# A graph layer on one core: the second product in one level of Strassen's form, with the segment scan and the sort laid out anew

## The edit

Two row tiles of a pair by the two halves of the hidden layer make a 2 by 2 operand, and the two halves of the hidden layer by the two output halves make the weights. One level of Strassen's form replaces the eight block products by seven. A group's second product becomes 14 slots (two pairs of row tiles, seven products each) of 6 blocks by 3 matmuls with 384 columns, in place of 4 by 12 by 6. VectorE and ScalarE make the seven row operands (three blocks, four sums) in high and low parts per pair of hidden tiles, through one float32 buffer (`hid`); the seven weight operands are made once, in the first group. VectorE adds the products into the output in 14 pieces of 384 columns in place of 4 of 768. The seven-product operands take the memory of the former scratch area, so the scan over the edges is done online in 10 pieces of 250 edges, three pairs of feature blocks each, with carried values, spread over the groups in 21 stages. The edges are sorted by indirect writes to DRAM and no longer by matmuls with one-hot matrices.

```diff
...
+    SLOT = ((0, 0, 0, True), (1, 1, 1, True), (3, 6, 0, False), (6, 3, 2, True), (4, 4, 0, False), (5, 2, 2, False),
+            (2, 5, 0, False))
+    READ_OUT = (-7, -5, 1, -1, 3, 4, 5)
...
+            def weight_sums(i):
+                b = ebuf[:, 2 * D * (i % 2):2 * D * (i % 2 + 1)].rearrange("p (s h n) -> p s h n", s=2, h=2)
+                pool.wait_ge(w2b_low, i + 1)
+                pool.tensor_tensor(b[:, 0, 0, :], b[:, 0, 1, :], b[:, 0, 0, :], ALU.subtract).then_inc(w2t_ready, 1)
+                pool.wait_ge(w2t_ready, 4 * i + 1)
+                pool.tensor_tensor(b[:, 0, 1, :], b[:, 1, 1, :], b[:, 0, 1, :], ALU.subtract).then_inc(w2t_ready, 1)
+                pool.wait_ge(w2t_ready, 4 * i + 2)
+                pool.tensor_tensor(b[:, 1, 1, :], b[:, 1, 1, :], b[:, 0, 0, :], ALU.subtract).then_inc(w2t_ready, 1)
+                pool.wait_ge(w2t_ready, 4 * i + 3)
...
+            for j in range(ET):
+                pool.indirect_dma_start(sorted_dram, bass.IndirectOffsetOnAxis(ap=pos_i[0:R, j:j + 1], axis=0), pair_i[0:R, j, :],
+                                        None, bounds_check=bound_e, oob_is_err=False).then_inc(edges_put, 16)
...
+                for i in range(MH):
+                    for half in range(2):
+                        m, j = i + MH * half, 2 * i + half
+                        o = (ps1[0], ps1[1], pq, pc)[j % 4]
+                        wait(pe, relu_done, MC * g + j - 3)
+                        if j == 2:
+                            wait(pe, fin_step, 2 * SLOTS * g)
...
+            def second_product(g, slot):
+                q, s = slot // SLOTS, slot % SLOTS
+                rows, weights, bank, begins = SLOT[s]
+                o = (pa[q], pq, pc)[bank]
+                wait(pe, fin_step, 2 * SLOTS * g + SLOTS * q + READ_OUT[s])
+                for m in range(MH):
+                    if slot == 0:
+                        wait(pe, opa_ready, MH * g + m + 1)
+                        if isinstance(g, int) and g == 0:
+                            pe.wait_ge(w2_ready, m + 1)
+                    if slot == 2:
+                        wait(pe, op_ready, MH * g + m + 1)
+                    rows_h, rows_l = (ops_all[:, at:at + P] for at in (((7 * i + rows) * MH + m) * PW + R * q for i in range(2)))
+                    pe.matmul(o[:, 0:HALF], rows_h, w2c[:, 0, weights, m, :], start=(begins and m == 0), stop=False, skip_group_check=True)
+                    pe.matmul(o[:, 0:HALF], rows_h, w2c[:, 1, weights, m, :], start=False, stop=False, skip_group_check=True)
+                    mm = pe.matmul(o[:, 0:HALF], rows_l, w2c[:, 0, weights, m, :], start=False, stop=(m == MH - 1), skip_group_check=True)
+                mm.then_inc(mm2_done, 1)
...
+            def hidden(g, i):
+                for half in range(2):
+                    m = i + MH * half
+                    wait(act, mm1_done, MC * g + 2 * i + half + 1)
+                    wait(act, op_ready, MH * g + i)
+                    act.activation(hid[:, half, :, :].rearrange("p r (q n) -> p r q n", q=2),
+                                   (ps1[0], ps1[1], pq, pc)[(2 * i + half) % 4][:, 0:GW].rearrange("p (q r n) -> p r q n", q=2, r=2), ACT.Relu,
+                                   scale=vcol[:, 13, m:m + 1], bias=vcol[:, 14, m:m + 1]).then_inc(relu_done, 1)
+                wait(act, relu_done, MC * g + 2 * i + 2)
+                act.activation(ops[:, 0, 0:2, i, 0:PW], hid[:, :, 0, :], ACT.Copy).then_inc(opa_high, 1)
+                act.activation(ops[:, 0, 2, i, 0:PW], hid[:, 1, 1, :], ACT.Copy).then_inc(opa_high, 1)
+            def sums_high(g, i):
+                wait(act, s_step, 4 * (MH * g + i + 1))
+                act.activation(ops[:, 0, 3:7, i, 0:PW], hid[:, :, :, :].rearrange("p h r n -> p (h r) n"),
+                               ACT.Copy).then_inc(ops_high, 1)
...
+            def exponents(e, i):
+                wait(act, scan_step, SCAN_STEPS * (THIRDS * e + i) + SCAN_EXP)
+                act.activation(row_ac, row_ac, ACT.Exp).then_inc(scan_exp, 1)
...
-            def hidden_low(g, m):
-                wait(dve, ah_ready, MC * g + m + 1)
-                dve.tensor_tensor(al[:, m, 0:GW], ps1[m % 2][:, 0:GW], ah[:, m, 0:GW], ALU.subtract).then_inc(al_ready, 1)
-
...
+            def block_low(g, i):
+                h = hid[:, :, :, :]
+                wait(dve, opa_high, 2 * (MH * g + i) + 1)
+                dve.tensor_tensor(ops[:, 1, 0:2, i, 0:PW], h[:, :, 0, :], ops[:, 0, 0:2, i, 0:PW], ALU.subtract)
+                wait(dve, opa_high, 2 * (MH * g + i) + 2)
+                dve.tensor_tensor(ops[:, 1, 2, i, 0:PW], h[:, 1, 1, :], ops[:, 0, 2, i, 0:PW], ALU.subtract).then_inc(opa_ready, 1)
+                dve.tensor_tensor(h[:, 1, 1, :], h[:, 0, 1, :], h[:, 1, 1, :], ALU.add).then_inc(s_step, 1)
+                dve.tensor_tensor(h[:, 0, 1, :], h[:, 0, 0, :], h[:, 0, 1, :], ALU.subtract).then_inc(s_step, 1)
+                wait(dve, s_step, 4 * (MH * g + i) + 1)
+                dve.tensor_tensor(h[:, 0, 0, :], h[:, 1, 1, :], h[:, 0, 0, :], ALU.subtract).then_inc(s_step, 1)
+                wait(dve, s_step, 4 * (MH * g + i) + 3)
+                dve.tensor_tensor(h[:, 1, 0, :], h[:, 1, 0, :], h[:, 0, 0, :], ALU.subtract).then_inc(s_step, 1)
+            def sums_low(g, i):
+                wait(dve, ops_high, MH * g + i + 1)
+                dve.tensor_tensor(ops[:, 1, 3:7, i, 0:PW], hid[:, :, :, :].rearrange("p h r n -> p (h r) n"),
+                                  ops[:, 0, 3:7, i, 0:PW], ALU.subtract).then_inc(op_ready, 1)
+            def finish(g, slot):
...
+                cols = base[:, 2 * q + t, HALF * half:HALF * (half + 1)]
+                dve.scalar_tensor_tensor(cols, (pa[q], pq, pc)[SLOT[s][2]][:, 0:HALF], scol[:, 3:4], cols, ALU.mult, ALU.add).then_inc(fin_step, 1)
...
+            def w2_blocks(i):
+                dve.wait_ge(in_w2part[i % 2], 32 * (i // 2 + 1))
+                for s in range(2):
+                    ins = dve.tensor_scalar(part(i)[:, D * s:D * (s + 1)], part(i)[:, D * s:D * (s + 1)],
+                                            v_w2[:, i + MH * s:i + MH * s + 1], None, ALU.mult)
+                ins.then_inc(w2b_scaled, 1)
...
+            def scan_max(e, i):
+                two = slice(2 * i, 2 * i + 2)
+                if i == 0:
+                    wait(dve, cut_in, 16 * (e + 1))
+                dve.tensor_copy(row_b[:, :, 0], carry[:, 0, two])
+                scan(e, i, 1, dve.tensor_scalar(row_a, msg[:, two, :], tcol[:, 0:1], None, ALU.mult))
+                for c in range(2):
+                    ins = dve.tensor_tensor_scan(row_b[:, c, 1:PW + 1], cutp[:, 0:PW], row_a[:, c, :], carry[:, 0, 2 * i + c:2 * i + c + 1],
+                                                 ALU.add, ALU.max)
+                scan(e, i, 2, ins)
+            def scan_shift(e, i):
+                two = slice(2 * i, 2 * i + 2)
+                dve.tensor_copy(carry[:, 0, two], row_b[:, :, PW])
+                dve.tensor_tensor(row_a, row_a, row_b[:, :, 1:PW + 1], ALU.subtract)
+                scan(e, i, 3, dve.tensor_tensor(row_c, row_b[:, :, 0:PW], spread(cutp[:, 0:PW], [P, 2, PW], 1), ALU.add))
+                scan(e, i, 4, dve.tensor_tensor(row_c, row_c, row_b[:, :, 1:PW + 1], ALU.subtract))
+            def scan_sums(e, i):
+                two = slice(2 * i, 2 * i + 2)
+                wait(dve, scan_exp, THIRDS * e + i + 1)
+                for c in range(2):
+                    ins = dve.tensor_tensor_scan(row_b[:, c, 1:PW + 1], row_c[:, c, :], row_a[:, c, :], carry[:, 1, 2 * i + c:2 * i + c + 1],
+                                                 ALU.mult, ALU.add)
+                scan(e, i, 5, ins)
+                dve.tensor_copy(carry[:, 1, two], row_b[:, :, PW])
+                scan(e, i, 6, dve.tensor_tensor(row_a, row_a, msg[:, two, :], ALU.mult))
+            def scan_weighted(e, i):
+                two = slice(2 * i, 2 * i + 2)
+                for c in range(2):
+                    ins = dve.tensor_tensor_scan(msg[:, 2 * i + c, :], row_c[:, c, :], row_a[:, c, :], carry[:, 2, 2 * i + c:2 * i + c + 1],
+                                                 ALU.mult, ALU.add)
+                scan(e, i, 7, ins)
+                dve.tensor_copy(carry[:, 2, two], msg[:, two, PW - 1])
+                scan(e, i, 8, dve.tensor_scalar(row_b[:, :, 1:PW + 1], row_b[:, :, 1:PW + 1], EPS_SUM, None, ALU.add))
+            def scan_reciprocal(e, i, c):
+                ins = dve.reciprocal(row_b[:, c, 1:PW + 1], row_b[:, c, 1:PW + 1])
+                if c == 1:
+                    scan(e, i, 9, ins)
+            def scan_quotient(e, i):
+                two = slice(2 * i, 2 * i + 2)
+                scan(e, i, 10, dve.tensor_tensor(msg[:, two, :], msg[:, two, :], row_b[:, :, 1:PW + 1], ALU.mult))
+                dve.scalar_tensor_tensor(msg[:, two, :], spread(cutp[:, 1:PW + 1], [P, 2, PW], 1), -1.0 / FAR, msg[:, two, :],
```

(176 more changed lines are left out.)

913 lines of the change are left out of this document (408 added, 505 removed).

## What the kernel has to compute

```python
h = jnp.maximum(_layernorm(x, axis=-1), 0.0)
# layer on h, with src, dst the ends of the edges
msg = jax.nn.relu(h[src]) + EPS_MSG
alpha = segment_softmax(msg * t, dst, N)
agg = jax.ops.segment_sum(msg * alpha, dst, num_segments=N)
z = (agg + h) @ W1 + b1
z = (z - bn_mean) * jax.lax.rsqrt(bn_var + EPS_BN) * bn_gamma + bn_beta
z = jax.nn.relu(z)
z = z @ W2 + b2
return x + (h + z)
```

## Where the time went without the edit

| quantity | value |
|---|---|
| measured time, median of 3 | 2127.26 us (2126.12 to 2129.47) |
| span of the profiled execution | 2124.0 us |
| TensorE matmul busy | 2015.5 us (95%) |
| VectorE busy | 955.9 us (45%) |
| ScalarE busy | 537.8 us (25%) |
| GpSimd busy | 671.6 us (32%) |
| TensorE's share of the chain that ended last | 70% (VectorE 22%) |
| TensorE's largest waits: first product for the low part; transposes for VectorE | 30.5 us; 28.5 us |

### One profiled run, no edit

One profiled execution on the slowest core, in us unless ns is written; L12 is line 12 of the kernel. 1 busy time (PEld: TensorE's weight loads), 2 busy tenths in 40 slices (PEclk: granted clock), 3 DMA queues, 4 the chain that ended last, 5 costly groups with the idle time before them and its releaser, 6 DMA issues.

```text
span 2124.0 us, 27637 instructions
## 1 busy us (share of the span) xinstructions
PE 2015.5 (95%) x10965; PEld 1117.2 (53%) x10967; DVE 955.9 (45%) x1152; ACT 537.8 (25%) x738; POOL 671.6 (32%) x798
## 2 busy tenths in 40 slices
PE   6589999999999999999999999999999999999997
PEld 5244555755555555645454545454545555554644
DVE  5768565231313232329494949494942313222210
ACT  1441303041413222231313131414130313223130
POOL 1733222243333333332423232323232232223100
PEclk9999999899999999999999999999999999999999
DMA  2301010112030312110202021111122021110000
GB/s 102 137 30 61 8 52 8 37 45 93 33 110 15 102 41 76 65 47 30 77 29 77 33 74 37 70 37 70 37 75 80 7 87 36 51 58 29 22 8 30
DMA packets 27663, 112.57 MB, mean 53 GB/s; under 512 B 4342, under 2 KB 12082, under 8 KB 25954
## 3 DMA queue, kind: packets, MB, share of 16 engines
q0 software_dynamic: 14400, 70.05, 9.8%
q1 hardware_dynamic: 13214, 41.86, 5.3%
HBM read 65.81 MB, written 46.82 MB: 53 GB/s over the span
## 4 chain that ended last, share of the span: by engine, by line
PE 70%; DVE 22%; issue 4%; ACT 2%; POOL 2%; DMA 1%; DVEq 0%; ACTq 0%; POOLq 0%
PE ps L526 13%; PE ps L527 13%; PE ps L528 13%; PE ps L546 4%; PE ps L549 4%; PE ps L548 4%; PE ps L547 4%; PE ps L550 4%; PE ps L551 4%; DVE arena L1003 4%; DVE arena L997 2%; DVE arena L998 2%; DVE arena L988 2%; DVE arena L987 2%; PE pst L496 1%
## 5 line engine op out<-in xcount | busy, mean ns | idle before, releaser
L526 PE MATMUL ps<-xth,w1h 128*128 128x500 f16 x1440 | 546.3, 379 | 30.5 <-DVE al L862 30.5
L527 PE MATMUL ps<-xtl,w1h 128*128 128x500 f16 x1440 | 543.4, 377 | 0.0
L528 PE MATMUL ps<-xth,w1l 128*128 128x500 f16 x1440 | 542.6, 377 | 0.0
L653 ACT ACTIVATE ps<-ps,vcol 128x500 f32<-128x500 f32 x240 | 177.8, 741 | 1223.1 <-PE ps L528 1223.1
L862 DVE TENSOR_TENSOR al<-ps,ah 128x500 f16<-128x500 f32 x240 | 162.1, 678 | 625.5 <-ACT ah L656 625.4
L546 PE MATMUL ps<-w,ah 128*128 128x384 f16 x960 | 315.9, 329 | 2.7 <-DVE base L868 2.7
L548 PE MATMUL ps<-w,ah 128*128 128x384 f16 x960 | 315.8, 329 | 0.0
L547 PE MATMUL ps<-w,ah 128*128 128x384 f16 x960 | 315.8, 329 | 0.0
L549 PE MATMUL ps<-w,ah 128*128 128x384 f16 x960 | 315.7, 329 | 0.0
L550 PE MATMUL ps<-w,al 128*128 128x384 f16 x960 | 315.4, 329 | 0.0
L551 PE MATMUL ps<-w,al 128*128 128x384 f16 x960 | 314.7, 328 | 0.0
(11 more groups left out here) (204 smaller groups left out, 1821.3 us busy)
## 6 DMA issues: line engine op xcount, KB each, us to landing
agg_scratch<-arena SPq DMA_DIRECT2D x30, 250.0 KB, 2.1
arena<-agg_scratch SPq DMA_DIRECT2D x6, 1250.0 KB, 5.3
agg_scratch<-arena SPq DMA_DIRECT2D x6, 1250.0 KB, 4.4
arena<-agg_scratch SPq DMA_DIRECT2D x5, 1500.0 KB, 7.7
w<-L_gnn_W_dram SPq DMA_DIRECT2D x6, 768.0 KB, 8.2
arena<-L_gnn_W_dram SPq DMA_DIRECT2D x3, 1536.0 KB, 10.0
out_dram<-base,idx_s POOLq DMA_INDIRECT x80, 3.1
arena<-dst_dram SPq DMA_DIRECT2D x1, 1220.7 KB
```

The costliest lines, as they stand in the source:

```text
L526: pe.matmul(ps1[m % 2][:, 0:GW], w1h[:, k, col], xth[:, k, :], start=(k == 0), stop=False)
L527: pe.matmul(ps1[m % 2][:, 0:GW], w1h[:, k, col], xtl[:, k, :], start=False, stop=False)
L528: mm = pe.matmul(ps1[m % 2][:, 0:GW], w1l[:, k, col], xth[:, k, :], start=False, stop=(k == KC - 1))
L653: act.activation(ps1[m % 2][:, 0:GW], ps1[m % 2][:, 0:GW], ACT.Relu, scale=vcol[:, 13, m:m + 1], bias=vcol[:, 14, m:m + 1]).then_inc(act_d ...
```

## Forecast, written ahead of the run

The prediction took TensorE to bound the steady groups: 2127 - 116 - 20 - 40 + 90 + 25 + 10 gives 2076 us, stated as 2080 us, with a range of 2025 to 2140 us.

## On the chip

The kernel now needs 7.4% more time.

The kernel takes 2285.37 us (median of 4 runs, 2280.62 to 2287.42) against 2127.42 us for the kernel before; the ratio is 1.0736 with a 95% interval of 1.0718 to 1.0754.

What follows compares the result with a forecast made beforehand.

Steps and rivals of the forecast that it cites:

- The strongest way to the other side: Every group: a chain per pair of 8.5 us, not 7.2 us, adds some 5 us of waiting; kernel near 2170 us, slower.
- The matmuls removed: Second product: 252 of 288 matmuls per group remain, saving 5.8 us per group, 116 us in all, nearly all on the path.
- a further gain of about 40 us: Old scan and edge stages: TensorE's waits there go, about 40 us.
- The chain per pair: Relus, copies and VectorE passes per pair of hidden tiles, through one buffer: 7.2 us, just under TensorE's 7.6 us.
- Plain groups should stay bound by TensorE: Groups without a scan: the 7.2 us chain per pair stays under TensorE's 7.6 us, so TensorE still sets their time.
- The groups with a scan: Ten groups: scan stages and statistics stretch a pair to 9 to 11 us; TensorE loses about 9 us each, 90 us.
- The first group: Head of the kernel: making seven weight operands through VectorE, ScalarE and GpSimd in turn adds about 25 us.
- The sort: Its one-hot matmuls go, about 20 us gained; its counting and the larger maximum pass add about 10 us.

## Looking back

### Why the prediction was wrong

It said 2080 us with a range of 2025 to 2140 us, and gave faster a chance of 0.82. Measured were 2285.4 us, slower. The strongest way to the other side that it named, a chain of 8.5 us per pair of hidden tiles in every group, isn't what happened; the pair's chain was sized well.

**The main cause.** The seven products were paid for with work on VectorE, and VectorE stood in TensorE's way wherever it had anything else to do. Matmul busy time fell by 101.8 us, TensorE's idle time rose by 263.5 us. The largest share is the scan over the edges, cut into pieces and placed in ten groups: with the first third of each piece, between the pairs of hidden tiles, cut to 4 of 250 columns, the kernel took 2194.7 us instead of 2285.4 us; with the part in the second product's slots cut, 2231.3 us. With GpSimd's additions cut it took 2204.8 us, with one weight part made in place of six 2238.9 us, and with all four cuts (two weight parts) 2039.3 us, below the 2127 us of before. These runs show where the time goes, and not that the seven products would win without the scan: the kernel before scans the edges too, and was not run without that.

**The matmuls removed: right per matmul, wrong in how many count.** The prediction took 5.8 us off each of 20 groups, 116 us, "nearly all on the path". With 36 matmuls per group left out of the kernel before and nothing else changed, edge groups fell from 97.5 to 91.7 us and tail groups from 95.0 to 89.2 us, which is that size. But the five groups filled with the old scan stayed at 105.8 us, and the whole gained 67.5 us. So the step fails already in the kernel before: it counts a saving on TensorE in stretches where VectorE sets the end; the old waits in those stretches were in the profile, and were credited as a further gain of about 40 us.

**The chain per pair: right.** The estimate was that the relus, copies and VectorE passes of one pair of hidden tiles, in turn through one buffer, take 7.2 us, just under the 7.6 us of TensorE. In a tail group, after the first pair, ScalarE's relus of neighbouring pairs stand 7.0 to 7.3 us apart, except for one pair with 10.8 us.

**"Plain groups should stay bound by TensorE": wrong, and this mechanism wasn't in the sum.** A tail group came out at 93.5 us and not near 89 us. In that one slow pair two of VectorE's passes took 2.03 and 2.02 us in place of 0.41 us, while GpSimd added rows for 3.89 us. Before, the low part was taken from a tile in PSUM: 70 of its 240 passes ran beside one of the same additions of GpSimd, and none of the 240 took over 0.68 us. The new passes have both inputs in SBUF. With GpSimd's additions cut to 8 of 768 columns, their means fell from 592 and 504 ns to 411 ns, tail groups to 90.9 us, and the kernel by 80.6 us.
The Trainium skill, on its page "SBUF — State Buffer", section "Who interferes with whom", says that a VectorE instruction with two SBUF inputs contends with a GpSimd instruction that reads SBUF, and that the port pair the two share is an exclusive lock, where issue order decides who blocks. The trace agrees: 2.03 us beside an addition, 0.41 us without.

**The groups with a scan: the mechanism was right, and its term is the one that failed most.** The prediction had a pair with scan stages behind it at 9 to 11 us, and it was 9.3 to 11.7 us. It drew from that a loss of 9 us per group, 90 us in ten. Measured are waits of 17.1 us in a group of 112.9 us: 12.2 us for the operands, 2.9 us for the edge rows, 2.0 us for output additions. With the first third of the scan cut, the first fell from 12.2 to 3.6 us and the others stayed; with the part in the slots cut, the first stayed at 12.1 us and most of the others went. So both places cost, by two different waits, and the sum had only the first. At full clock TensorE's work in such a group would be, by the distances between matmuls, 45.6 us for the first product, 252 x 0.162 = 40.8 us for the second and 36 x 0.107 = 3.9 us of transposes: 90.3 us, or 903 us in ten groups. The ten took 1135.9 us, so by this estimate TensorE lost some 233 us there and not 90 us (16.6 us of it in the sort's wait below).

**The clock was not in the sum.** After most of the longer waits TensorE's matmuls start 0.32 us apart for a while and no longer 0.16 us: the granted clock is at its lower level, 1.2 GHz (0.50 of full in the trace), and returns to 2.4 GHz. In the ten groups 4 to 13 the mean granted clock was 0.92 (0.98 before). Beside its waits such a group took 112.9 - 17.1 = 95.8 us for the 90.3 us of work. Some 5.5 us per group is thus left, most of it the clock as I read it. In the run with the first third of the scan cut, two groups with the same work and nearly the same waits (9.4 and 9.1 us) took 102.3 us at a granted clock of 0.98 and 106.3 us at 0.94: 4.0 us apart, a price of this size.

**The first group: far too small.** Predicted was 25 us for the seven weight operands; the group grew by 67.6 us, with a granted clock of 0.76, and the way to it by 15.5 us. With one weight part made in place of six the kernel took 46.5 us less. TensorE's longest wait there, 27.6 us, is for the next group's normalised rows, which stand in ScalarE's program behind its copies of the weight parts; with one part it was 11.0 us. As I read it, the rest stays with program order: VectorE stands 13.9 us before statistics of rows that have not come, and 15 us of TensorE's wait is for an output addition behind the loads for the sort. These two were read from the trace and not tried alone.

From the trace after, the end of the weight work in group 0, all engines (start, length, instruction, idle before):

```profile
197.80 1.15 DVE L1011 TENSOR_SCALAR ebuf<-ebuf,vcol 128x768 f32<-128x768 f32 x2 [4.27 <-DMA ebuf<-L_gnn_W_dram]
...
203.54 0.48 PE L640 MATMUL pa<-w2c,ops_all 128*128 128x384 f16 x1 [8.75 <-DVE w2c L1025]
203.82 0.52 PE L641 MATMUL pa<-w2c,ops_all 128*128 128x384 f16 x1
204.14 0.52 PE L642 MATMUL pa<-w2c,ops_all 128*128 128x384 f16 x1
...
207.49 1.48 ACT L739 ACTIVATE w2c<-ebuf 128x1536 f16<-128x1536 f32 x1 [5.88 <-POOL ebuf L416]
209.00 1.76 DVE L1025 TENSOR_TENSOR w2c<-ebuf,w2c 128x1536 f16<-128x1536 f32 x1 [5.61 <-ACT w2c L739]
```

Each part goes through VectorE, ScalarE, VectorE, GpSimd, ScalarE and VectorE in turn, behind its load, and TensorE waits 8.75 us for the next of them; when it starts again, its matmuls stand 0.32 us apart.

**The sort: one wait was not in the sum.** It took off 20 us for the sort's matmuls and added 10 us for the counting and the larger maximum pass. Groups 1 and 2, which hold sort work, became 25.0 us shorter. But the first group with a scan took 127.9 us where the next took 112.9 us: GpSimd issues twenty indirect reads of the sort in a row there, ScalarE waits 23.57 us for factors that GpSimd computes after them, and TensorE 16.64 us for ScalarE. No run took these reads away alone.

### What to carry to other kernels

Before trading matmuls for work on another engine, find for each stretch which engine sets its end, and count the saving only where TensorE does; in the kernel before, with an eighth of the second product's matmuls left out, that was 67.5 us of 116 us. Then lay the new work into the program order of the engine that does it: a microsecond of VectorE between two links of the chain that feeds TensorE cost 0.9 us here, one in the slots of the second product 0.4 us. A pass that moves from one PSUM input to two SBUF inputs must be costed beside what GpSimd does at the same time.

### What the runs showed of the hardware

A copy of 2 columns on VectorE (L1124) took 1.76 us when it met a GpSimd addition, and 853 ns on average; with GpSimd's additions cut to 8 of 768 columns it took 162 ns. So a short single-input copy in SBUF was held up as the two-input passes were. Waits of 2.3 us in five otherwise equal tail groups were followed by the lower clock in two (0.98 on average) and not in the others (1.00), and all five took 93.5 us: where the clock held, the time came back as a wait of 1.7 us for VectorE at the next transposes.
